# Zeroing two DRAM row buffers in twelve pieces, and a new job order on all engines

**Profile.** One profiled execution on the slowest core, in us unless ns is written; L12 is line 12 of the kernel. 1 busy time (PEld: TensorE's weight loads), 2 busy tenths in 40 slices (PEclk: granted clock), 3 DMA queues, 4 the chain that ended last, 5 costly groups with the idle time before them and its releaser, 6 DMA issues.

```text
span 808.1 us, 19093 instructions
## 1 busy us (share of the span) xinstructions
PE 679.3 (84%) x6993; PEld 475.4 (59%) x6993; DVE 601.2 (74%) x1699; ACT 430.9 (53%) x862; POOL 364.1 (45%) x532
## 2 busy tenths in 40 slices
PE   3699986898988789999999799898888465989872
PEld 1355655565655455766756576666666353878661
DVE  3787895989988687888988698998765256575364
ACT  3377683858574647586846576776653343302000
POOL 6322252435334673444456635544544854431530
PEclk9799996989988897999999999999998777799987
DMA  6796849962451555969897898949869699797332
GB/s 184 190 193 173 172 121 254 317 133 65 81 110 43 122 121 128 212 151 215 180 251 179 214 180 204 212 111 217 233 182 311 218 225 251 206 245 228 98 111 91
DMA packets 245746, 144.09 MB, mean 178 GB/s; under 512 B 178435, under 2 KB 221845, under 8 KB 245653
## 3 DMA queue, kind: packets, MB, share of 16 engines
q1 hardware_dynamic: 214452, 114.56, 59.6%
q10 hardware_dynamic: 26208, 14.68, 6.9%
q0 software_dynamic: 4992, 13.64, 5.5%
HBM read 63.41 MB, written 41.16 MB: 129 GB/s over the span
## 4 chain that ended last, share of the span: by engine, by line
PE 46%; DVE 24%; issue 9%; POOL 7%; ACT 6%; another core or an unknown queue 4%; DMA 3%; ACTq 0%; DVEq 0%; SPq 0%; POOLq 0%
PE bank L1452 17%; PE ring L1452 8%; PE bank L1535 5%; DVE qst L1152 4%; PE ring L1489 2%; PE ring L1516 2%; PE ring L1494 2%; PE ring L1565 2%; DMA yg<-ybuf,slot_i 2%; PE ring L1511 2%; PE ring L1601 2%; DVE acc L1334 2%; POOL ubuf L722 2%; ACT hh L895 1%
## 5 line engine op out<-in xcount | busy, mean ns | idle before, releaser
L1152 DVE TENSOR_REDUCE qst<-ring 128x4 f16<-128x1024 f32 (+1 forms) x96 | 115.5, 1222 | 22.8 <-PE ring L1494 16.8
L874 ACT ACTIVATE probs<-ring 128x1024 f32<-128x1024 f32 x96 | 96.8, 1019 | 50.8 <-PE ring L1516 44.9
L672 POOL TENSOR_TENSOR rot<-rope_a,rope_b 128x512 f32<-128x512 f32 x32 | 43.4, 1355 | 112.2 <-DVE rope_b L1135 75.5
L1452 PE MATMUL ring<-wblk,blkT 128*128 128x256 f16 x600 | 75.2, 284 | 7.7 <-DMA wblk<-wx 6.1
L1452 PEld LDWEIGHTS ring<-wblk,blkT 128*128 128x128 f16 x600 | 60.0, 102 | 18.5 <-issue 8.6
L1535 PE MATMUL bank<-probs,v 128*32 128x128 f32 x1536 | 67.2, 299 | 3.7 <-DVE lg L1244 2.4
L1334 DVE SCALAR_TENSOR_TENSOR acc<-ring,gd,acc 128x256 f32<-128x256 f32 x96 | 39.8, 477 | 36.4 <-PE ring L1452 21.1
L722 POOL DMA_INDIRECT ubuf<-urow,slot_i x52 | 52.0, 1001 | 22.9 <-issue 13.9
L737 POOL DMA_INDIRECT yg<-ybuf,slot_i x40 | 39.5, 987 | 50.2 <-DVE fin L1349 22.7
L1511 PE MATMUL ring<-causal_t,identb 128*128 128x256 bf16 x256 | 46.4, 284 | 11.6 <-ACT estage L967 4.6
L1535 PEld LDWEIGHTS bank<-probs,v 128*32 128x32 f32 x1536 | 39.7, 116 | 22.7 <-issue 16.3
(11 more groups left out here) (217 smaller groups left out, 1726.1 us busy)
## 6 DMA issues: line engine op xcount, KB each, us to landing
wblk<-wx SPq DMA_DIRECT2D x100, 256.0 KB
ybuf<-estage SPq DMA_DIRECT2D x25, 512.0 KB
ubuf<-urow SPq DMA_DIRECT2D x2, 4608.0 KB, 23.2
estage<-in_WrT SPq DMA_DIRECT2D x16, 256.0 KB, 3.2
wx<-wblk SPq DMA_DIRECT2D x16, 256.0 KB, 2.5
xin<-in_x ACTq DMA_DIRECT2D x14, 256.0 KB, 3.5
ctx<-in_ctx ACTq DMA_DIRECT2D x14, 256.0 KB, 2.9
xres<-in_x ACTq DMA_DIRECT2D x14, 256.0 KB, 5.0
```

What stands on the lines that cost most here:

```text
L672: g.tensor_tensor(rot[:].rearrange("p s h d -> p (s h d)"), rope_a[:], rope_b[:], ALU.add).then_inc(p_rot, 1)
L874: a.activation(probs[j % PB][:], ring_of(b.n, f"t{j}")[:], ACT.Exp, scale=DA ** -0.5).then_inc(e_done, 1)
L1152: v.tensor_reduce(to, src[:].rearrange("p (r k q) -> p r k q", r=2, q=keys), axis=AX.X, op=ALU.max, negate=True).then_inc(m_done, 1)
L1452: last = m.matmul(dst, lhsT, rhs, start=k == 0, stop=k == len(pieces) - 1)
```

**Timings so far.**

| what | before |
|---|---|
| time, median of 3 (lowest to highest) | 810.54 us (809.21 to 813.54) |
| profiled execution: own time / span | 809.84 us / 808.1 us |
| busy: PE / DVE / ACT / POOL | 679.3 / 601.2 / 430.9 / 364.1 us |
| chain that ended last: PE / DVE / issue / POOL / ACT | 46 / 24 / 9 / 7 / 6 % |
| the two zeroing writes, 4608 KB each: median from issue to landing | 23.2 us |
| their issues on SyncE's queue | 130.6 and 131.3 us |
| mean granted TensorE clock | 0.907 of full speed |

**Computes.**

```python
x = x + attn(layernorm(x), w_qkv, w_out)                   # rope, causal softmax
x = x + xattn(layernorm(x), ctx, ctx, gates, outnorm)      # decay matrix from gates
u = layernorm(x)
s = softmax(u @ centroids.T + expert_biases)
g = one_hot(top_k(s, 2)) * values
x = x + u + sum_e g[e] * (u @ Wr[e].T + br[e]) + (sum_s u @ Ws[s].T + sum(bs)) / 2
```

**Change tried.** The two zeroing writes become twelve, two per step in steps 2 to 7; what waits for them waits for all twelve. The pipeline has 31 steps in place of 30. All job lists, the order in which the PSUM rings are used and the names that share a PSUM bank are new. Helpers that can transpose q, k and qm on TensorE come in, with a threshold of 16 in `TURNED`; there are 16 sequences, numbered from 0, so the transposes by DMA are kept for all of them. Cut to its core (each engine's list is shown in part):

```diff
+CLEARS = 6
-STEPS = 30
+STEPS = 31
+TURNED = {'q': 16, 'k': 16, 'qm': 16}
...
         BANKS = [
-            ["aT", "gT", "h0", "oT1", "qk1", "v0"],
-            ["b1", "o1", "rt", "uT", "w1"],
-            ["b0", "gates", "oT0", "qk0", "w0", "xT"],
-            ["disp", "h1", "o0", "v1"],
+            ["b0", "o0", "oT0"],
+            ["b1", "o1", "oT1", "qk0", "rt"],
+            ["disp", "h0", "qk1", "uT", "v0", "v1", "w1"],
+            ["aT", "gT", "gates", "h1", "w0", "xT"],
         ]
...
-            def clear_rows():
-                sp.wait_ge(made, 3)
-                for u in ubuf:
-                    sp.dma_start(u.rearrange("(k p) c -> p k c", p=128),
-                                 urow[:, ROWS - 1].rearrange("p t l c -> p (t l c)")[:, 0:2 * C].unsqueeze(1).broadcast_to([128, MOST, 2 * C])
+            def clear_rows(i, place):
+                part = 2 * (i - 2) + place
+                if 0 <= part < 2 * CLEARS:
+                    sp.wait_ge(made, 3)
+                    sp.dma_start(ubuf[part // CLEARS].rearrange("(k p) c -> p k c", p=128)[:, bass.ts(part % CLEARS, MOST // CLEARS)],
+                                 urow[:, ROWS - 1].rearrange("p t l c -> p (t l c)")[:, 0:2 * C].unsqueeze(1).broadcast_to([128, MOST // CLEARS, 2 * C])
                                  ).then_inc(u_zero, 16)
...
# SyncE's list
-                if late(l1): k_turn(l1, 0)
-                if early(l1): k_turn(l1, 0)
...
-                if early(l1): q_turn(l1, 0)
-                if late(l1): q_turn(l1, 0)
...
-                if i == 5: clear_rows()
-                if quad_at(i + 1, 0, False): load_quad(*quad_at(i + 1, 0, False))
...
+                if quad_at(i, 0, False): load_quad(*quad_at(i, 0, False))
+                if early(by_dma(l1, "q")): q_turn(l1, 0)
...
+                clear_rows(i, 0)
...
+                clear_rows(i, 1)
+                if late(by_dma(l0, "k")): k_turn(l0, 0)
...
+                if late(by_dma(l0, "q")): q_turn(l0, 0)
                 if quad_at(i - 1, 2, True): store_quad(*quad_at(i - 1, 2, True))
+                if quad_at(i, 0, True): store_quad(*quad_at(i, 0, True))
+                if early(by_dma(l0, "k")): k_turn(l0, 0)
                 if l7 and l7.n >= DENSE: send(l7)
...
# GpSimd's list
-                if late(l6): f_rstd_step(l6)
+                if part_at(i - 6, 0) is not None: scatter(part_at(i - 6, 0), 0)
+                if part_at(i - 6, 1) is not None: scatter(part_at(i - 6, 1), 1)
...
+                if part_at(i - 6, 2) is not None: scatter(part_at(i - 6, 2), 2)
...
                 if late(l3): r_rstd_step(l3)
+                if late(l5): f_rstd_step(l5)
+                if late(l5): u_low(l5)
...
-                if part_at(i - 5, 0) is not None: scatter(part_at(i - 5, 0), 0)
-                if part_at(i - 5, 1) is not None: scatter(part_at(i - 5, 1), 1)
-                if part_at(i - 5, 2) is not None: scatter(part_at(i - 5, 2), 2)
...
# ScalarE's list
+                if early(l5): f_norm(l5)
+                if early(l5): u_high(l5)
...
+                expert_hi(i, 0)
...
-                if early(l5): f_norm(l5)
-                expert_hi(i, 0)
-                if early(l5): u_high(l5)
...
# VectorE's list
+                if group_at(i - 6) is not None: place(group_at(i - 6))
...
-                if group_at(i - 5) is not None: place(group_at(i - 5))
...
# TensorE's list
-                if l7 and l7.n >= DENSE: dense(l7, 2)
...
-                if l7 and l7.n >= DENSE: dense(l7, 5)
...
+                if l6 and l6.n >= DENSE: dense(l6, 2)
...
+                if l6 and l6.n >= DENSE: dense(l6, 5)
```

More of the change, by code:

```diff
@@ L304, in late, with by_dma, by_pe @@
             return b if b and b.n >= LATE else None
+        def by_dma(b, kind):
+            return b if b and b.n < TURNED[kind] else None
+        def by_pe(b, kind):
+            return b if b and b.n >= TURNED[kind] else None
         def yg_of(n):
@@ L525, in body @@
                 l0, l1, l2, l3, l4, l5, l6, l7 = seqs_at(i)
-                expert_load(i, 0)
-                if late(l1): k_turn(l1, 0)
-                if early(l1): k_turn(l1, 0)
-                expert_store(i, 0)
-                if early(l1): q_turn(l1, 0)
-                if late(l1): q_turn(l1, 0)
-                expert_store(i, 1)
-                expert_load(i, 1)
-                expert_load(i, 3)
-                if late(l1): q_turn(l1, 1)
+                if early(l7) and l7.n < DENSE: keep(l7)
@@ new lines, in body @@
+                if join_at(i - 1, 0, False) is not None: reload(join_at(i - 1, 0, False))
+                if quad_at(i - 1, 1, False): store_quad(*quad_at(i - 1, 1, False))
+                if join_at(i - 2, 0, False) is not None: store_out(join_at(i - 2, 0, False))
+                expert_load(i, 0)
+                expert_load(i, 3)
+                expert_load(i, 1)
+                expert_store(i, 1)
+                if late(by_dma(l2, "qm")): qm_turn(l2, 1)
+                if join_at(i - 1, 0, True) is not None: store_out(join_at(i - 1, 0, True))
@@ L536, in body @@
+                if early(by_dma(l2, "qm")): qm_turn(l2, 1)
+                if early(by_dma(l1, "k")): k_turn(l1, 1)
+                expert_store(i, 2)
                 expert_load(i, 2)
+                if early(by_dma(l1, "q")): q_turn(l1, 1)
+                if late(by_dma(l1, "k")): k_turn(l1, 1)
+                if late(by_dma(l1, "q")): q_turn(l1, 1)
                 if quad_at(i - 1, 1, True): store_quad(*quad_at(i - 1, 1, True))
-                if late(l1): k_turn(l1, 1)
-                if early(l2): qm_turn(l2, 1)
@@ L548, in body @@
-                expert_store(i, 2)
-                if late(l1): qm_turn(l1, 0)
+                if quad_at(i, 0, True): load_quad(*quad_at(i, 0, True))
+                expert_store(i, 3)
+                if quad_at(i, 1, False): load_quad(*quad_at(i, 1, False))
+                clear_rows(i, 0)
                 if join_at(i, 0, True) is not None: reload(join_at(i, 0, True))
-                if late(l4) and l4.n < DENSE: keep(l4)
-                if early(l1): qm_turn(l1, 0)
+                if late(by_dma(l1, "qm")): qm_turn(l1, 0)
@@ L553, in body @@
                 if quad_at(i, 1, True): load_quad(*quad_at(i, 1, True))
-                if early(l6) and l6.n < DENSE: keep(l6)
-                if join_at(i - 6, 1, False) is not None: store_out(join_at(i - 6, 1, False))
+                if l2 and l2.n == B - 1: resident()
+                if quad_at(i, 2, True): load_quad(*quad_at(i, 2, True))
                 if join_at(i - 1, 1, True) is not None: store_out(join_at(i - 1, 1, True))
+                if early(by_dma(l1, "qm")): qm_turn(l1, 0)
@@ L557, in body @@
+                clear_rows(i, 1)
+                if late(by_dma(l0, "k")): k_turn(l0, 0)
+                if late(l6) and l6.n < DENSE: keep(l6)
+                if join_at(i - 5, 1, False) is not None: store_out(join_at(i - 5, 1, False))
+                if late(by_dma(l0, "q")): q_turn(l0, 0)
                 if quad_at(i - 1, 2, True): store_quad(*quad_at(i - 1, 2, True))
-                if i == 5: clear_rows()
-                if quad_at(i + 1, 0, False): load_quad(*quad_at(i + 1, 0, False))
+                if quad_at(i, 0, True): store_quad(*quad_at(i, 0, True))
@@ L744, in body @@
                 if early(l5): finish_r(l5)
-                if late(l6): f_rstd_step(l6)
+                if early(l0): p_rstd_step(l0)
+                if i == 0: make_masks()
+                if part_at(i - 6, 0) is not None: scatter(part_at(i - 6, 0), 0)
+                if part_at(i - 6, 1) is not None: scatter(part_at(i - 6, 1), 1)
+                if late(l6): f_sum(l6)
+                if late(l0): p_rstd_step(l0)
+                if part_at(i - 6, 2) is not None: scatter(part_at(i - 6, 2), 2)
@@ L746, in body @@
                 if part_at(i - 6, 3) is not None: scatter(part_at(i - 6, 3), 3)
[L747 to L749 removed]
+                if join_at(i - 1, 0, False) is not None: collect(join_at(i - 1, 0, False))
+                if early(l5): f_rstd_step(l5)
                 if early(l4): mask_E(l4)
[L751 removed]
+                if i == 0: make_rows()
@@ L752, in body @@
+                if early(l5): u_low(l5)
+                if part_at(i - 6, 4) is not None: scatter(part_at(i - 6, 4), 4)
+                if part_at(i - 6, 5) is not None: scatter(part_at(i - 6, 5), 5)
                 if i == 1: make_tables()
[L753 to L758, removed]
+                if early(l0): rotate(l0, 0)
@@ L781, in _ @@
+                if late(l4): h_rstd_step(l4)
             for i in range(STEPS):
@@ L1034, in body @@
-                if late(l3): next_xres(l3)
-                if late(l3): tr_out(l3)
+                if late(l4): columns(l4)
+                if late(l0): p_norm(l0)
+                if early(l1): v_out(l1, 1)
+                if early(l0): p_norm(l0)
+                if early(l3): oT_out(l3, 1)
+                if late(l5): h_norm(l5)
```

(333 more changed lines are left out.)

210 lines of the change are left out of this document (50 added, 160 removed), and 26 rows, old and new, of the table PLACES.

**Forecast.** No single engine was taken to set the time, but in-order engines waiting for each other; -6 - 8 - 0.5 + 4, about -11 us, gave 800 us, range 780 to 822 us.

**After the run.** The kernel now needs 2.7% less time.

| | before | after |
|---|---|---|
| median (lowest to highest), 10 runs each | 810.48 us (806.89 to 813.89) | 790.79 us (786.17 to 799.96) |
| ratio | 1 | 0.973, 95% interval 0.970 to 0.976 |
| profiled execution, own time / span | 809.84 / 808.1 us | 800.45 / 798.7 us |

The change saves 19.7 us by the medians of all ten runs (2.4%).

What follows compares the result with a forecast made beforehand.

Steps and rivals of the forecast that it cites:

- the stall of 6.3 us: At about 130 us TensorE waits for the low part of urow; u_high ahead of the expert jobs removes it: minus 6 us.
- the drain: Pipeline's end, 648 to 808 us: dense products z2 to z5 and late router's preparation move earlier, filling idle TensorE: minus 8 us.
- the zeroing: Two large writes, 135 to 160 us: spreading their bytes over six steps moves nothing off the path, credited 0 to 1 us.
- later scatters: On GpSimd, all scatters of the last group now stand ahead of the last layer-norm statistics: plus 4 us.
- busy share of 0.91: TensorE busy 22.7 of 25 us, 135 to 160 us, beside the large writes; used to argue the zeroing is worth little.
- two gather waits of 9.1 and 8.4 us: Waits in the chain at the drain, 648 to 808 us, claimed to keep their order and stay.
- The way to the other side: SyncE waiting for transposes ahead of its stores adds about 1 us in most of 23 loaded steps, drain fills nothing: about 825 us.

**Why the prediction was right in direction and too small.**

The forecast was 800 us in a range of 780 to 822, from four terms: a stall (-6), the drain (-8), the zeroing (-0.5) and later scatters (+4). Measured were 790.8 us against 810.5. The main cause is the new order as a whole, and most of it in steps 10 to 17, where the next sequences, the quads (blocks of gathered rows) and the joins of their results overlap: with the new order up to step 10 and the old one behind, the kernel took 804.9 us; with the new order up to step 18, 792.3 us. The split of the zeroing belongs to it: the new order with two large writes took 798.3 us. That the direction came out right is in part luck: of the 14 us promised by the stall and the drain, the stall taken away alone gave nothing and the drain 1.5 to 6 us by the way of counting, while the largest gain came from steps for which the sum had no term.

- **The step that failed first: the sum had no term for the middle.** It said that the rest of the time is engines in program order that wait for each other, and then priced only the one visible stall and the drain. Steps 10 to 17 brought 12.6 us by the medians. Between the same two instructions of VectorE (sequences 9 and 14) the stretch took 195.5 us in the kernel before, 194.3 us with the new order up to step 10 only and 179.7 us with it up to step 18; of the last difference 9.2 us is TensorE at its upper clock level throughout (mean granted clock 0.96 to 1.00), 5.4 us less idle time. The idle time is the steady part: it is 19.7 and 20.0 us in those two traces with the old order there and 14.3 to 15.4 us in three with the new one, of which two have a clock of 1.00 and one, the changed kernel's own, 0.96 (187.0 us). In the kernel before, that stretch holds no single long stall that a row would price: the longest waits of TensorE there are 4.6 and 2.4 us. Which engine's list shortens it stays open.
- **Part of that gain went through TensorE's clock, which no term of the sum had.** The Trainium skill, page "TensorE: Matmul & The Clock Gate", section "HAM oscillation — how this bites in real kernels", describes a kernel in which waits between bursts of matmuls lower the clock again and again, so that a wait costs more than its length. The traces agree in part: with the old order from step 10, TensorE is busy 2.4 of the 5.4 us from 596.5 us on, and the granted clock of the next 5.4 us is 0.50, the lower level; but not every pause lowers it: with the new order up to step 18 TensorE is idle for 4.3 of the 15.0 us from 555.0 us on, and the clock stays at 1.00.
- **The zeroing was mis-sized: credited 0 to 1 us, it is worth 7.5 us in the new order by the medians (12 us by the ratios to the kernel before).** TensorE's busy share of 0.91 beside the large writes was read as proof that they cost nothing. But they hold up SyncE's queue, where the transposes of the next step stand: with the new order and two writes the transpose behind them took 17.2 us to issue, TensorE then waited 4.8 us for the next one, and that run, level at sequence 2 with one that has the same order and twelve pieces, was 7.1 us behind it at sequence 3 and stayed so. In the old order the stall of 6.3 us covered it.
- **The stall of 6.3 us was seen rightly and priced wrongly.** Taken away alone, by putting the high part of urow ahead of the expert conversion, it gave 811.7 us against 811.9: nothing. The step was 7.7 us earlier, and the large writes, uncovered, took it back. In the changed kernel it gave no lead there either: VectorE's cast of the running maximum comes 5.7 us later than before for sequence 1 (121.4 against 115.7 us), and for sequence 2, behind the stall, at about the same time (158.8 against 158.3 us). Terms that were added as if independent were not: the twelve pieces alone, in the old order, made the kernel slower (824.8 us).
- **The drain was credited 8 us; 1.5 us by the medians** (792.3 us with the old drain behind the new order up to step 18, 790.8 us with the new; 6 us by the ratios to the kernel before, so that its size is not settled). An earlier middle did not shorten it: the old drain took 175.6 us behind the old middle and 189.1 us behind the new one. The two gather waits of 9.1 and 8.4 us, said to stay, are no longer among the longest pieces of the chain.
- **The later scatters were priced at 4 us; their cost at the end was not measured apart.** VectorE's residual sum waited 11.6 us in the drain before, while GpSimd ran scatters, and 19.3 us after. With the old drain it waited 12.4 us behind the old middle and 16.9 us behind the new one, so the longer wait is not shown to come from the new place of the scatters.
- **The way to the other side did not come.** SyncE's waits ahead of the transposes of q and k are 63.8 us in all after and 76.4 us before, and TensorE has no wait for a transposed q or k in the trace after; SyncE's new list is needed in the middle: with its old list there the kernel took 825.1 us.

**What to carry to other kernels.**

When in-order engines are all 45 to 85% busy and a change rewrites all their lists, the visible stalls are not the sum: one stall hides the next, and many short ones can cost TensorE's clock as well (0.93 to 0.96 in the middle stretch of four traces with the old order there, 0.96 to 1.00 in three with the new one). Before a large transfer is called harmless, look at what stands behind it on the queue that issues it, not at how busy the engines are beside it. And a part of such a change, taken alone, may be a loss: the pieces need an order in which nothing urgent stands behind them.

**What the runs showed of the hardware.**

- Issuing a DMA is not always short: behind two writes of 4608 KB, the issue of one DMA transpose took 17.2 us on SyncE in the new order and 8.0 us in the kernel before, where the same transpose behind a piece of 768 KB took 1.2 us in the run with the new order up to step 18 (SyncE's queue, from 136 us: start us, us that the issue took, what):

```profile
136.17 1.23 SPq L499 DMA_DIRECT2D ubuf<-urow  x1
144.44 1.24 SPq L525 DMA_TRANSPOSE kT<-kst  x1
145.78 1.27 SPq L517 DMA_TRANSPOSE qT<-qst  x1
```
